# Value products of the second attention: two 64-row matmuls in place of one 128-row matmul, issued alternately

## What was changed

In the second attention each product of a head pair takes only the 64 partitions that hold its heads, instead of all 128 of which half hold zeros. The loops over head pairs and sequences are exchanged, so that successive products alternate between partitions 0 to 63 and 64 to 127, and between two PSUM banks. The first attention takes the new loop order too, with all 128 partitions.

```diff
-                        for hp in range(2):
-                            for b in range(4):
-                                src = sC[:, q].rearrange("p (b g) q -> p b g q", b=4)[:, b, :, 0:NPATCH]
-                                ins = mm(ps[:, 4 + 2 * n + hp, b * 96:(b + 1) * 96], vC[:, 4 * q + b, hp * P:(hp + 1) * P], src,
+                        for b in range(4):
+                            for hp in range(2):
+                                own = slice(64 * hp, 64 * hp + 64) if kind == "E" else slice(0, P)
+                                src = sC[own, q].rearrange("p (b g) q -> p b g q", b=4)[:, b, :, 0:NPATCH]
+                                ins = mm(ps[:, 4 + 2 * n + hp, b * 96:(b + 1) * 96], vC[own, 4 * q + b, hp * P:(hp + 1) * P], src,
                                          start=True, stop=True)
```

## The computation

```python
q = (x @ wq).reshape(b, t, HQ, K)
k = (x @ wk).reshape(b, t, HKV, K)
v = (x @ wv).reshape(b, t, HKV, V)
...
scores = jnp.where(mask, scores, -jnp.inf) / np.float32(np.sqrt(K))
p = jax.nn.softmax(scores, axis=-1)
out = jnp.einsum('bghtT,bThv->btghv', p, v).reshape(b, t, HQ * V)
return out @ wo
```

## Where the time went without the edit

| What | Value |
|---|---|
| Time, median of 3 runs | 844.53 us (841.49 to 846.56) |
| Span of the profiled execution (its time is known by this span alone) | 840.5 us |
| TensorE matmul busy | 701.7 us, 83% of the span |
| TensorE weight load busy (overlaps the matmuls) | 603.5 us, 72% |
| VectorE / ScalarE / GpSimd busy | 530.7 / 369.3 / 279.0 us |
| Mean granted TensorE clock | 0.935 of full speed |
| Chain that ended last, by engine | PE 47%, issue 16%, DVE 15%, POOL 13% |
| Share of L1506 (the changed line) in that chain | 7% |

### Profiler output for the unedited kernel

How to read it: one execution, slowest core, us unless ns; L and a number is a source line. 1 busy time by engine, 2 the same in 40 slices (tenths; PEclk the granted TensorE clock), 3 DMA queues, 4 the chain that set the end, 5 groups by cost and what they waited for, 6 DMA issues and landing times.

```text
span 840.5 us, 11441 instructions
## 1 busy us (share of the span) xinstructions
PE 701.7 (83%) x4067; PEld 603.5 (72%) x4067; DVE 530.7 (63%) x957; ACT 369.3 (44%) x728; POOL 279.0 (33%) x281
## 2 busy tenths in 40 slices
PE   3798874999999988999977899899898731799994
PEld 2788862898989966787864667477577531799994
DVE  2666663657575756688868682945818564477873
ACT  3244433556565546656651305143053310576652
POOL 1313131344353553331416260320601172034444
PEclk9899996899999999999989899999899955799998
DMA  9423494000000030000000000000010123616531
GB/s 271 178 91 112 175 300 88 1 0 2 1 0 0 1 117 11 1 1 0 0 1 0 1 1 1 0 1 0 19 56 2 50 114 98 253 59 237 191 140 63
DMA packets 27432, 55.40 MB, mean 66 GB/s; under 512 B 5010, under 2 KB 18850, under 8 KB 25858
## 3 DMA queue, kind: packets, MB, share of 16 engines
q1 hardware_dynamic: 23986, 39.02, 14.6%
q0 software_dynamic: 3408, 15.88, 5.2%
HBM read 40.71 MB, written 14.19 MB: 65 GB/s over the span
## 4 chain that ended last, share of the span: by engine, by line
PE 47%; issue 16%; DVE 15%; POOL 13%; DMA 4%; ACT 3%; POOLq 0%; DVEq 0%; ACTq 0%; SPq 0%
POOL a_lo L496 8%; PE ps L1506 7%; PE ps L1546 6%; PE ps L1490 5%; PE ps L1325 5%; PE ps L1327 5%; PE ps L1326 5%; PE ps L1466 4%; DMA work_a<-in_x 3%; PE ps L1475 3%; DVE work L802 2%; DVE work_a L648 2%; POOL work L516 1%; DVE xa_lo L623 1%; DVE wbig L818 1%
## 5 line engine op out<-in xcount | busy, mean ns | idle before, releaser
L516 POOL TENSOR_TENSOR work<-work 128x384 f32<-128x384 f32 x56 | 54.7, 999 | 160.3 <-DVE work L802 160.2
L496 POOL TENSOR_TENSOR a_lo<-work_b,a_hi 128x384 fp32r<-128x384 f32 x64 | 69.0, 1084 | 101.2 <-ACT a_hi L1129 101.1
L1325 PE MATMUL ps<-wtok_hi,xa_hi 128*128 128x256 f32 x192 | 62.0, 323 | 19.0 <-DVE xa_lo L623 12.5
L1506 PEld LDWEIGHTS ps<-wbig 128*128 128x128 f32 x512 | 62.9, 203 | 10.5 <-issue 9.0
L1506 PE MATMUL ps<-wbig 128*128 128x96 f32 x512 | 63.8, 287 | 7.5 <-DVE wbig L831 7.4
L1490 PEld LDWEIGHTS ps<-work 128*128 128x128 f32 x512 | 66.6, 203 | 2.4 <-issue 1.3
L1466 PE MATMUL ps<-work,w2q 128*128 128x384 f32 x160 | 58.0, 514 | 10.9 <-DVE work L802 7.1
L1490 PE MATMUL ps<-work 128*128 128x96 f32 x512 | 65.6, 284 | 0.0
L1141 ACT ACTIVATE work_b<-ps,vecs 128x384 f32<-128x384 f32 x64 | 37.2, 581 | 57.3 <-DVE work_b L744 28.5
L750 DVE TENSOR_TENSOR work_b<-work_b 128x384 f32<-128x384 f32 x60 | 36.1, 604 | 39.8 <-ACT work_b L1141 39.2
L802 DVE TENSOR_TENSOR work<-ps,const 128x384 f32<-128x384 f32 x112 | 54.0, 545 | 8.0 <-PE ps L1466 7.9
(11 more groups left out here) (223 smaller groups left out, 1891.4 us busy)
## 6 DMA issues: line engine op xcount, KB each, us to landing
work_a<-in_x SPq DMA_DIRECT2D x24, 384.0 KB, 3.6
xs<-rows SPq DMA_DIRECT2D x2, 3072.0 KB, 19.6
w_even<-in_wexp SPq DMA_DIRECT2D x4, 1024.0 KB, 6.1
w_even<-in_wexp SPq DMA_DIRECT2D x8, 512.0 KB, 5.0
w_odd<-in_wexp SPq DMA_DIRECT2D x4, 1024.0 KB, 5.6
rest_rows<-xs SPq DMA_DIRECT2D x8, 387.0 KB, 3.5
xs_rows<-xs SPq DMA_DIRECT2D x8, 384.0 KB, 4.1
rows<-in_wtok SPq DMA_DIRECT2D x4, 512.0 KB, 11.8
```

What stands on the lines that cost most here:

```text
L496: nc.gpsimd.tensor_tensor(al[:, c % 4, :], accB[:, c % 4, :], ah[:, c % 4, :].bitcast(F32), ALU.subtract).then_inc(FB["lo_ready"], 1)
L516: ins = nc.gpsimd.tensor_tensor(dst, by_batch(tC[:, p % 2, a, :]), by_batch(tC[:, p % 2, b, :]), op)
L1325: mm(dst, w[0], x[0], start=first, stop=False)
L1506: ins = mm(ps[:, 4 + 2 * n + hp, b * 96:(b + 1) * 96], vC[:, 4 * q + b, hp * P:(hp + 1) * P], src, start=True, stop=True)
```

## Measured

Run time stayed within half a per cent, up by 0.39%.

The kernel became slightly slower: 848.38 us (median of 20 runs, 845.56 to 851.24) against 845.12 us for the kernel before (20 runs, 841.49 to 847.73); the ratio is 1.0039, with a 95% interval of 1.0027 to 1.0051. The forecast was 833 us.

A forecast was written before the change was run, and what follows sets the result against it. TensorE was taken to set the pace around the second attention's products; 14 us from overlapping halves plus 1 us in the last block made 15 us, about 11.5 us arriving: 833 us, range 828 to 845 us.

The forecast's parts named there:

- three quarters to four fifths of 15 us: Second attention: share of the 15 us saved on products expected to reach the kernel's end, about 11.5 us.
- ScalarE's or VectorE's copies: Second attention: ScalarE's copies or VectorE's row copies may become the last wait before the projection, eating part of the 15 us.
- at best 55 ns: Second attention's 256 products: if halves run fully side by side, 111 ns each become 55, saving 14 us.
- a floor of 111 ns in the weight load: Changed products: the 128-column weight load likely sets 111 ns each, which 64 rows don't shorten; gain only from concurrency.
- standing behind one another or behind other matmuls: Second attention: TensorE sets the pace around the changed products, so time taken from them should mostly reach the end.
- 1 us for that run at the low clock: Last block's first run, 5.41 us for 32 at a low clock: saves 1 us beyond the 14 us.
- The fear of ScalarE's copies: Second attention: ScalarE's copies may become the last wait before the projection, one reason not all 15 us arrive.
- The strongest way to the other side: Halves run one after the other, pitch stays 111 ns, time about 844.5 us; chances 0.24 the same, 0.06 slower.
- The drains of some 20 ns: Between halves running one after the other: drains of some 20 ns each would make the time about 849 us.

## Review

### Why the prediction was wrong

The step that failed is the one from the shorter products to the end of the kernel: that three quarters to four fifths of 15 us would arrive, with only ScalarE's or VectorE's copies to eat the rest. TensorE's granted clock took it, and more: in the traces blocks 2 to 4 of the second attention became 8.4 us longer although their products ran beside each other. The sum put the clock of the work around the products at no cost, without a reason; no term allowed for a loss.

**The mechanism of the gain was right in part.** The forecast said that load and product on one half of the rows would run beside those on the other, and that 111 ns per matmul would become at best 55 ns. At the full clock it is 61 ns (32 in 1.96 us). The Trainium skill, "TensorE: Matmul & The Clock Gate", Part 3 on packing small matmuls, says that matmuls on different groups of rows run at the same time; the trace agrees: the same half-row matmuls took 83 ns each with eight in a row on one half, and 61 ns alternated. But the forecast had put the whole gain down to this, with a floor of 111 ns in the weight load that 64 rows wouldn't lift. That floor didn't hold: 28 of the 50 ns came with the 64 rows alone, eight matmuls in a row on one half. Whether the load itself became shorter or was better hidden, no run tells. In the first of the four blocks the gain arrived: 18.7 us became 15.7 us.

**The main cause of the measured outcome is the lost clock in the other three blocks.** A block's products come in two runs of 32 matmuls. In blocks 2 to 4 TensorE computes rows of the routing for the block before between and behind these runs: transposes and products of 8 columns. With full-length runs around them the clock stayed full in blocks 2 and 3; with the runs shortened it fell to half, and work that the change doesn't touch was slowed: in block 3 six transposes went from 0.67 to 1.49 us and the output projection from 10.59 to 12.23 us. In the last block the clock fell in both traces about when TensorE had waited for the softmax; before, it was back at full after 3.4 us, and after the change it stayed at half for 23.9 us, until 664 us. Over the whole program the mean granted clock was 0.921 to 0.935 in 37 executions before and 0.899 to 0.913 in 20 after.

The two traces, each block from its first product to the end of its output projection:

| Stretch | before, us | after, us | difference |
|---|---|---|---|
| Block 1 | 18.7 | 15.7 | -3.0 |
| Block 2 | 22.8 | 24.0 | +1.2 |
| Block 3 | 22.8 | 23.9 | +1.1 |
| Block 4 | 25.1 | 31.2 | +6.1 |
| All else | | | -1.4 |
| Span | 840.5 | 844.5 | +4.0 |

Of the -1.4 us, 1.1 us lie between blocks 2 and 3, where the clock was low for 6.9 us in the trace before and for 3.4 us in that after. The first attention, which takes the new loop order too, changed little: block 1 begins at 501.9 us before and at 502.3 us after.

**What the runs showed of the cause.** It isn't that half-row products are bad for the clock in themselves: with each of them issued twice, so that the runs were as long as before (3.75 us), the clock stayed full through blocks 2 and 3 and the time was 846.25 us, inside the spread of before. And full rows don't protect: with half of the products left out and the rest on full rows (runs of 1.76 us) the clock fell in blocks 2 and 3 and stayed low in the last, and the time was 844.0 us, inside the spread of before although work was missing. Both are single executions. The loss belongs to the blocks with routing rows: with the halves in the first block alone, blocks 2 and 3 kept the full clock and the kernel took 842.84 us, 0.9987 of before (0.9966 to 1.0007). It is enough to shorten the run behind the routing rows: with those alone on halves it took 845.57 us, 1.0013 of before (0.9995 to 1.0032), and the clock fell in that run. Block 3 began there at 606.5 us, much as before (607.0 us), so in this block no earlier start is needed for the loss. With the halves not alternated it took 853.55 us, 1.0100 of before. In all seven changed kernels' and the old kernel's traces, the clock held through blocks 2 and 3 only in the three whose runs there had their full length. Each kernel has one trace. The mere duration of the runs doesn't order the losses, though: with the halves not alternated the runs were longer than with the change (2.64 against 1.96 us), yet the mean clock was no higher (0.906 to 0.912), and in the trace it came back later in block 3. What in a run keeps the clock is left open.

**The last block is only half explained.** With its products back on full rows and halves in the first three blocks, the kernel took 849.36 us, no faster than with the change, where 842 to 844 us were expected. In that trace and in that with halves in the first block alone, the last block held exactly the instructions of before, began 1.1 to 1.7 us earlier, and took 29.6 and 28.4 us instead of 25.1 us, because the clock fell behind its routing rows. So full-length runs didn't keep the clock there. Whether the earlier start did it isn't shown: the block was never shifted alone, and executions of one kernel differ among themselves. The one trace of the kernel before has the highest mean clock of its range (0.935, of 0.921 to 0.935), and the trace with halves in the first block alone the lowest of its twelve executions (0.925; the others 0.928 to 0.936). The last block may thus lose the clock in some executions of the kernel before too, and how much of its 6.1 us the change causes is open.

**Points that were off besides.** The forecast read the changed runs as standing behind one another or behind other matmuls; the last block's first run stands behind VectorE's transposes of the probabilities. It added 1 us for that run at the low clock. That run did shrink, from 5.41 to 3.73 us, but TensorE then waited 1.46 us for VectorE's input of the routing, which before had been ready only just in time. The fear of ScalarE's copies was right in direction and small: in block 1 a second copy of 0.87 us came onto the chain.

The strongest way to the other side was taken to be that the halves would not overlap. They did overlap, and the time ended on that side all the same. The drains of some 20 ns that it priced are shown by no run.

### What to carry to other kernels

A faster TensorE run is worth what the trace says only if the clock is still granted afterwards. Before shortening a run, look at what lies around it: where it stands beside short products, transposes or a wait, price the whole stretch up to the next long run of products once at full and once at half clock. And when a change moves the time little, compare the durations of unchanged instructions first; here the untouched projection, 10.59 against 12.23 us, pointed to the clock at once.

### What the runs showed of the hardware that was not expected

Half-row f32 products of 96 columns took 83 ns each (2.64 us for 32) even with four products (eight matmuls) in a row on the same half, against 111 ns on full rows; alternated between the halves they took 61 ns. More than half of the gain per matmul thus comes without alternating.

At the lower clock the halves gain as much as at the full one: alternated half-row runs of 32 took 3.66 us, 114 ns each, and a full-row run that lay nearly all at that clock 6.85 us, 214 ns each. A half-row run at half clock therefore takes what a full-row run takes at the full clock, and nothing is won by it.

The six transposes that follow the first run took 0.81 us at full clock behind half rows, with 32 matmuls in the run or 64, and 0.66 us behind full rows, with 32 matmuls or 16. No run tells what the 0.15 us is. (Of the 1.49 us that six transposes took behind the second run, as much may be owed to this and not to the clock.)
